# A six-stage decoder on one Trainium2 core: router weights spread to all partitions through DRAM instead of through the matrix engine

## The chip, the core and the metric

The kernel runs on one core of a Trainium2 chip. The core has TensorE (PE, matrix products), VectorE (DVE), ScalarE (ACT), GpSimd (POOL) and SyncE (SP), which here only issues transfers between DRAM and the on-chip memory. Matrix products read on-chip memory (SBUF) and write one of eight accumulation banks (PSUM, `ps0` to `ps7`). The five engines run their own instruction streams and meet at semaphores. The metric is the device time of one execution in microseconds (us).

## What is computed

`x` holds 16 blocks of 128 tokens by 256 features (called sequences or turns below). Each goes through six residual stages, each followed by a layer norm; all of it is float32.

```python
x = _layernorm(x + _L0_attn_ref(x, ...))                 # 16 heads of 16, causal
x = _layernorm(x + _L0_xattn_ref(x, ctx_2048, ctx_2048)) # causal, keys and values are the raw context
x = _layernorm(x + _L0_ffn_ref(x, ...))                  # 16 experts, gated, attention among the mixed q, k, v
x = _layernorm(x + _L1_attn_ref(x, ...))                 # 16 query heads, 4 key heads, causal
x = _layernorm(x + _L1_xattn_ref(x, ctx_2048, ctx_2048, mask, ...)) # linear attention with ReLU features
x = _layernorm(x + _L1_ffn_ref(x, ...))                  # gated FFN, 704 wide, rank-16 experts, top 2 of 8
```

The expert stage is the one that changes. Its router gives every token 16 weights `w`, and the weighted experts are summed:

```python
logits = _l2norm(x, -1) @ _l2norm(sim_matrix, 0) - sigmoid(gates)
w = softmax(masked relu(logits)) * (mask > 0)            # tokens x 16 experts
q, k, v = (einsum('ne,neh->nh', w, einsum('nc,ech->neh', x, p)) for p in (q_proj, k_proj, v_proj))
ao = causal_attention(q, k, v)
out = einsum('enh,ehc->nc', einsum('ne,nh->enh', w, ao), o_proj)
```

## The kernel before

The six stages are five in the program: A (the first two attentions, scores 0 and 1), M (the experts), C (keys, features and the feature-value product of the context), B (the two attentions of the second layer) and F (the last FFN). The 16 turns are pipelined: in one period of the steady part PE works on A of turn t-4 or t-5, M of t-5 or t-6, C and B of t-6 or t-7, and F of t-7. The order of the work is written out, as one table for each engine (`HEAD_PE`, `ORDER_PE`, `TAIL_PE` and the like for ACT, DVE, POOL and SP). `A5 pv1` in a period table is step pv1 of stage A for turn t-5; the digits behind an @ of a PE entry are its PSUM banks. An engine does its steps strictly in that order, so a step that has to wait holds up all that stands behind it on its engine.

Names that the prediction uses, by step: `A q`, `A k`, `A v` project; `A sc0`, `A sc1` are scores (16 products on 32 rows each); `mk` adds the causal mask and `mx` takes maxima on DVE, `ex` are the exponentials on ACT; `tp` turns the probabilities on DVE in 32 by 32 blocks (line 1192), ten instructions of 32 partitions x 512 for one set; `pv` sums the values (line 604), `pj` projects out. `A rT` transposes the softmax sums. `M xT`, `M lg`, `M rt` are the transposed input, the router's product and its 16-element arithmetic on DVE. `M e.0` to `M e.7` (line 699) are the expert products, 32 matmuls of 128x384 in eight steps, `M o.0` to `M o.3` (line 727) the output products.

The experts need each weight `w[token, e]` as a row over tokens on all 128 partitions, tile `m_wbc` of 128 x 4 x 512. Before, this goes: DVE writes the 16 weights into a 128x128 tile `m_pT`, four in each 32-column block (`M.w4`); PE transposes it (`M wT`, line 679) and ACT copies the result to `m_p` (`M wt`); PE multiplies a 0/1 selection (`sel`) with it, 16 matmuls on 32 rows each (`M wb`, line 687), which puts each row on all partitions of four banks; ACT copies the four banks to `m_wbc` (`M wc.0` to `.3`, line 941). POOL then makes `m_wx` = `m_wbc` x `m_xT` (`M wx.n`, line 1109), each of which feeds the four matmuls of `M e.n`. `m_wx` has two buffers.

Ahead of the tables stands a preamble block: SP loads the first turn, DVE, PE and POOL normalise the router's matrix `simn` (column norms by a ones matrix, line 455, power -1/2 on POOL, line 464) and transpose the value bias (line 458). Then SP issues the expert weights (8 loads, 6 MB, and `wmo`, 2 MB) and the seven loads of context weights, and goes on to its table.

## Time and profile before

| | us |
|---|---|
| median of 3 runs | 1337.76 (1336.77 to 1339.54) |
| the profiled execution's own time | 1335.51 |
| its span, first to last instruction | 1333.7 |
| PE busy | 1219.1 (91%) |
| DVE busy | 1001.4 (75%) |
| ACT busy | 713.0 (53%) |
| POOL busy | 457.9 (34%) |

The chain of work that ended last is PE for 86% of the span. In the slices of 33 us PE is far from full only in the first four and somewhat at the end; in the middle it repeats a period of 75.2 us in which it has work for all but 1.3 us. So in the middle any instruction taken off PE counts, as far as nothing else is late; in the head what counts is the chain of waits.

### The profile page before, as it was taken

To read this page: it belongs to the slowest core of one execution; us is meant where nothing else is said; L and a number is where in the kernel's file an instruction comes from. 1 tells how busy PE (TensorE), PEld (TensorE's weight loads), DVE (VectorE), ACT (ScalarE), POOL (GpSimd) and SP (SyncE) were. 2 spreads that over 40 slices of the span, in tenths; PEclk is the share of its full clock that TensorE was granted. 3 is DMA by queue.
4 is the path that set the end of the run, shared out by engine and by line. 5 is a ranking of instruction groups with operands and counts; after the bars stand their busy time and mean duration, and the time that the engine had idled before them with its cause. 6 is when DMAs were issued, how large, how long until landed. Compare 5 with 4: busy or idle time off the path is not lost.

```text
span 1333.7 us, 26088 instructions
## 1 busy us (share of the span) xinstructions
PE 1219.1 (91%) x9434; PEld 942.9 (71%) x9434; DVE 1001.4 (75%) x2231; ACT 713.0 (53%) x2575; POOL 457.9 (34%) x581
## 2 busy tenths in 40 slices
PE   2249799999999999999999999999999999999977
PEld 1136678686877778686877768687877868676855
DVE  3455778888787888888787888888787888776353
ACT  2134536566584746566584746556484646555342
POOL 1014142334243342434243342435244333425222
PEclk8559799999999999999999999999999999999988
DMA  8800000000000000000000000000000000000000
GB/s 283 221 8 10 8 5 18 1 17 5 17 6 9 14 5 17 1 17 6 17 5 8 15 5 17 1 17 5 17 5 5 18 5 5 1 5 1 5 0 9
DMA packets 60031, 27.87 MB, mean 21 GB/s; under 512 B 45952, under 2 KB 57984, under 8 KB 59904
## 3 DMA queue, kind: packets, MB, share of 16 engines
q1 hardware_dynamic: 59904, 26.20, 7.4%
q8 instruction: 77, 1.26, 0.4%
q14 instruction: 50, 0.41, 0.1%
HBM read 24.09 MB, written 2.10 MB: 20 GB/s over the span
## 4 chain that ended last, share of the span: by engine, by line
PE 86%; DVE 7%; ACT 3%; SPq 2%; issue 2%; POOL 0%; DMA 0%; DVEq 0%; ACTq 0%; POOLq 0%
PE ps L699 25%; PE ps L727 8%; PE ps L584 7%; PE ps L856 7%; PE ps L578 7%; PE ps L866 6%; PE ps L594 4%; PE ps L604 4%; DVE probsT L1192 4%; PE ps L876 4%; PE ps L569 3%; PE ps L879 3%; PE ps L817 2%; SPq L471 2%; PE ps L687 1%
## 5 line engine op out<-in xcount | busy, mean ns | idle before, releaser
L699 PE MATMUL ps<-wmoe,m_wx 128*128 128x384 f32 x1024 | 345.4, 491 | 0.1
L699 PEld LDWEIGHTS ps<-wmoe,m_wx 128*128 128x128 f32 x1024 | 192.1, 191 | 127.5 <-issue 7.4
L1192 DVE STREAM_TRANSPOSE probsT<-a_probs 32x512 f32<-32x512 f32 x320 | 224.4, 701 | 8.7 <-ACT a_probs L948 2.7
L1109 POOL TENSOR_TENSOR m_wx<-m_wbc,m_xT 128x512 f32<-128x512 f32 x128 | 161.8, 1269 | 189.1 <-PE ps L699 173.5
L948 ACT ACTIVATE a_probs<-a_probs,a_nmax 128x128 f32<-128x128 f32 x512 | 197.2, 388 | 13.7 <-DVE a_nmax L1180 13.7
L1131 POOL TENSOR_TENSOR f_gu<-f_gu 128x384 f32<-128x384 f32 x96 | 94.0, 998 | 132.4 <-ACT f_gu L1032 132.4
L727 PE MATMUL ps<-wmo,m_wbc 128*128 128x256 f32 x512 | 115.7, 380 | 0.0
L1084 POOL TENSOR_TENSOR a_ve<-a_mv,eps 128x1 f32<-128x1 f32 x32 | 6.1, 189 | 319.0 <-DVE a_mv L1166 319.0
L1192 DVE STREAM_TRANSPOSE probsT<-b_probs 32x512 f32<-32x512 f32 x160 | 112.3, 702 | 2.2
L727 PEld LDWEIGHTS ps<-wmo,m_wbc 128*128 128x128 f32 x512 | 96.0, 190 | 12.7 <-POOL m_wbc L1116 0.2
L856 PE MATMUL ps<-f_xT,wgu 128*128 128x128 f32 (+1 forms) x768 | 100.4, 282 | 4.8 <-ACT f_gu L1027 3.8
L1174 DVE TENSOR_TENSOR a_probs<-ps,mask 128x512 f32<-128x512 f32 x128 | 84.2, 683 | 26.3 <-PE ps L594 26.0
L948 ACT ACTIVATE b_probs<-b_probs,b_nmax 128x128 f32<-128x128 f32 x256 | 99.0, 389 | 0.4
L856 PEld LDWEIGHTS ps<-f_xT,wgu 128*128 128x128 f32 (+1 forms) x768 | 91.9, 188 | 10.1 <-ACT f_gu L1027 4.2
L948 ACT ACTIVATION_READ_ACCUMULATOR a_probs<-a_probs,a_nmax 128x1 f32 x512 | 96.6, 189 | 0.0
L866 PE MATMUL ps<-f_rm,wb 128*128 128x256 f32 (+1 forms) x384 | 94.2, 383 | 0.7 <-DVE f_rm L1368 0.7
L1116 POOL TENSOR_TENSOR m_wbc<-m_wbc,m_aoT 128x512 f32<-128x512 f32 x64 | 79.6, 1273 | 37.8 <-ACT m_aoT L941 37.8
L977 ACT ACTIVATE m_qkv<-ps 128x128 f32<-128x128 f32 x16 | 4.4, 277 | 161.1 <-PE ps L699 161.1
L1180 DVE TENSOR_REDUCE a_nmax<-a_probs 128x4 f32<-128x512 f32 x128 | 83.7, 678 | 1.4
L1376 DVE TENSOR_TENSOR f_gu<-ps,f_gu 128x512 f32<-128x512 f32 x96 | 65.7, 685 | 23.2 <-PE ps L866 17.0
L866 PEld LDWEIGHTS ps<-f_rm,wb 128*128 128x128 f32 (+1 forms) x384 | 65.6, 181 | 10.6 <-DVE f_rm L1368 1.2
L876 PE MATMUL ps<-f_gu,wad 128*128 128x256 f32 x192 | 61.3, 401 | 1.2 <-POOL f_gu L1131 1.2
(246 smaller groups left out, 2286.6 us busy)
## 6 DMA issues: line engine op xcount, KB each, us to landing
wmoe<-in_moe_qkv SPq DMA_DIRECT2D x8, 768.0 KB, 11.6
a_xq<-in_x SPq DMA_DIRECT2D x64, 32.0 KB, 2.3
a_cq<-in_ctx SPq DMA_DIRECT2D x64, 32.0 KB, 2.2
a_xin<-in_x SPq DMA_DIRECT2D x16, 128.0 KB, 2.3
a_cx<-in_ctx SPq DMA_DIRECT2D x16, 128.0 KB, 2.1
wmo<-in_moe_o SPq DMA_DIRECT2D x1, 2048.0 KB, 20.5
out<-f_res SPq DMA_DIRECT2D x16, 128.0 KB, 1.7
wgu<-in_f_gu SPq DMA_DIRECT2D x1, 1408.0 KB, 7.7
```

The costliest lines, as they stand in the source:

```text
L578: mm = nc.tensor.matmul(b[:, m * P:(m + 1) * P], w[:, c, o + m * P:o + (m + 1) * P], src[:, c, :], start=(c == 0), stop=(c == KC - 1))
L584: mm = nc.tensor.matmul(b[:, 0:n], src[:, c, :], w(c), start=(c == 0), stop=(c == KC - 1))
L699: mm = nc.tensor.matmul(b[:, 0:3 * H0], M.wx[:, n % RING, j * P:(j + 1) * P], wmoe[:, c, G * g + j, :], start=(n == 0 and j == 0), stop=(n ...
L727: mm = nc.tensor.matmul(b[:, 0:D], M.wbc[:, g, j * P:(j + 1) * P], wmo[:, G * g + j, :], start=(g == 0 and j == 0), stop=(g == G - 1 and j ...
L856: mm = nc.tensor.matmul(b[0:w, m * P:(m + 1) * P], wgu[:, c, o:o + w], F.xT[:, c, :], start=(c == 0), stop=(c == KC - 1))
L866: mm = nc.tensor.matmul(b[0:w, m * 2 * P:(m + 1) * 2 * P], wb[:, o:o + w], xam[:, m, :, :], start=True, stop=True)
L876: mm = nc.tensor.matmul(ha[:, 0:2 * P], wad[0:w, f, :], g3(f)[:, 1:3, :], start=(f == 0), stop=(f == FC - 1))
L948: a = nc.scalar.activation(p, p, ACT.Exp, bias=S.nmax[:, 4 * j + n:4 * j + n + 1], accum_out=S.rsum[:, h:h + 1])
L1109: nc.gpsimd.tensor_tensor(M.wx[:, n % RING, :].rearrange("p (j t) -> p j t", j=G), M.wbc[:, g, :].rearrange("p (j t) -> p j t", j=G), M.xT ...
L1131: nc.gpsimd.tensor_tensor(g3(f), g3(f), u3(f), ALU.mult).then_inc(F.h_sb, 1)
L1174: nc.vector.tensor_tensor(S.probs[:, j, :].rearrange("p (h k) -> p h k", h=4), bank(step, j)[:, :].rearrange("p (h k) -> p h k", h=4), mas ...
L1192: v = nc.vector.transpose(probsT[cols, :, :].rearrange("p g (h q) -> p (g h) q", q=P)[:, :, rows], S.probs[rows, :, :].rearrange("p g (h k ...
```

## The change

The matrix product that spreads the router's weights goes, with its four ACT copies, its selection matrix `sel` and the tile layout of four weights in each 32 columns. Now the 16 weights are a plain 128x16 tile, the transpose gives 16 rows (`M.wT`, 16x128), SP stores them to an 8 KB DRAM tensor `gate` (step `M ws`), waits for the store, and loads them back four times, each time four rows as one row of 512 to all 128 partitions (step `M wb`, now on SP). The first two loads share a semaphore, and so do the last two; POOL's `M wx.0` waits for the first pair.

The preamble loses its PE and POOL part. The column norms are now taken in the first turn's `A pv0`, the power in `A n0`, the scaling in `A nm0`; the value bias is transposed ahead of `A v` and copied on DVE ahead of `A va`. In the first turn's A and the last turn's B the probabilities are turned in two halves of two banks, 20 instructions of half width instead of ten, and the first half waits only for its two banks. SP issues the second turn's quadrant loads ahead of the expert and context weights. And all tables are new.

```diff
-FROM, TO = 7, 19
+FROM, TO = 7, 18
...
-A1 v@6 | A1 q@1 | A1 k@5 | M0 xT@3 | M0 lg@5 | M0 wT@0 | M0 wb@2061 | A1 sc0@7325 | M0 e.0@4 | M0 e.1 | M0 e.2
+A0 v@0 | A0 q@1 | A0 k@7 | A0 sc0@6405 | A0 rT@3 | C0 k@6 | C0 v@0 | A0 pv0@2 | A0 pj@3 | A0 xT@4 | A0 sc1@5241
...
+M5 wb | A3 lc | A2 lq | C4 lm | A3 lx | M4 ws | F7 st
...
-        M.w4, M.wT = M.pT, M.p
+        M.w16, M.wT = M.pT[:, 0:E0], M.p[0:E0, :]
+        gate = nc.dram_tensor("gate_weights", (E0, P), F32, kind="Internal").ap()
...
+                    if A.turn == 1:
+                        moe_weights()
+                        context_weights()
+
+                def m_weights_stored():
+                    sp.wait_ge(M.wT_sb, nth(M.wT_sb, 1))
+                    sp.dma_start(gate, M.wT).then_inc(M.w_st, 16)
+
+                def m_weights_spread():
+                    sp.wait_ge(M.w_st, nth(M.w_st, 16))
+                    if M.turn:
+                        sp.wait_ge(M.mo_ps, nth(M.mo_ps, 0))
+                    for g in range(G):
+                        load(M.wbc[:, g, :], gate[G * g:G * g + G, :].rearrange("e t -> (e t)").unsqueeze(0).broadcast_to([P, BANK]), M.w_ld[g // 2])
...
-                moe_weights()
-                context_weights()
...
+                    if A.turn == 0:
+                        for c in range(KC):
+                            nc.tensor.transpose(b[:, D + c * P:D + (c + 1) * P], bv0[:, c * P:(c + 1) * P], ident)
...
+                    if A.turn == 0:
+                        for c in range(KC):
+                            nc.tensor.matmul(b[:, D:D + E0], ones, simsq[:, c, :], start=(c == 0), stop=(c == KC - 1))
...
-                def m_weights_spread():
-                    pe.wait_ge(M.wT_sb, nth(M.wT_sb, 1))
-                    b = [opened("M wb", M.wbc_sb, g + 1, g) for g in range(G)]
-                    for j in range(G):
-                        for g in range(G):
-                            r = slice(32 * g, 32 * g + 32)
-                            mm = nc.tensor.matmul(b[g][:, j * P:(j + 1) * P], sel[r, j, :], M.wT[r, :],
-                                                  start=True, stop=True, tile_position=(32 * g, 0))
...
-                    "M wc": lambda g: copied(M.wbc[:, g, :], bank("M wb", g)[:, :], M.wb_ps, g + 1, M.wbc_sb),
...
+                    if A.turn == 0:
+                        pool.wait_ge(norm_sb, 1)
+                        nc.gpsimd.tensor_tensor(simr[:, :], simr[:, :], neg_half16[:, :], ALU.pow).then_inc(inverse_sb, 1)
...
-                    pool.wait_ge(M.wbc_sb, nth(M.wbc_sb, g + 1))
+                    pool.wait_ge(M.w_ld[g // 2], nth(M.w_ld[g // 2], 32))
...
+                    alone = (S is A and S.turn == 0) or (S is B and S.turn == SEQS - 1)
+                    dve.wait_ge(S.prob, nth(S.prob, G * k + 2 * half + 2 if alone else G * k + G))
```

Three places of the new order. The first is PE in the steady part from the last FFN products ahead of the router's transpose to the first expert product. Before (line 679 is `M wT`, 687 `M wb`, 856, 866, 876 and 879 the FFN's steps `F b`, `F l` and `F d`, 594 `A sc0`, 699 `M e`):

```order
L679 MATMUL ps<-cst,m_pT 128x128
L856 MATMUL ps<-f_xT,wgu 64x128 x4
L866 MATMUL ps<-f_rm,wb 64x256 x2
L687 MATMUL ps<-m_p,sel 128x128 x16
L876 MATMUL ps<-f_gu,wad 128x256
L879 MATMUL ps<-wd,f_gu 128x256
L876 MATMUL ps<-f_gu,wad 128x256
L879 MATMUL ps<-wd,f_gu 128x256
L876 MATMUL ps<-f_gu,wad 128x256
L879 MATMUL ps<-wd,f_gu 128x256
L594 MATMUL ps<-a_xT,a_qe 128x128 x4
```

and now (698 is `M wT`, 874 `F l`, 586 `A k`, 592 `A v`, 884 and 887 `F d`, 602 `A sc0`, 707 `M e`):

```order
L698 MATMUL ps<-cst,m_pT 16x128
L874 MATMUL ps<-f_rm,wb 128x256 x2
L874 MATMUL ps<-f_rm,wb 64x256 x2
L586 MATMUL ps<-a_xT,wqkv 128x128 x4
L592 MATMUL ps<-wqkv,a_xT 128x256 x2
L884 MATMUL ps<-f_gu,wad 128x256
L887 MATMUL ps<-wd,f_gu 128x256
L884 MATMUL ps<-f_gu,wad 128x256
L887 MATMUL ps<-wd,f_gu 128x256
L602 MATMUL ps<-a_xT,a_qe 128x128 x4
```

The sixteen spreading products are gone, and `F l.4`, `A k` and `A v` have moved from ahead of the transpose to behind it, so more of PE's work lies between the transpose and the first expert product, while the transpose comes earlier in the period.

The second is SP in the head, behind the preamble. Before (L471 is the helper that issues a load):

```order
L471 DMA wmoe<-in_moe_qkv 128x1536 x8
L471 DMA wmo<-in_moe_o 128x16x256
L471 DMA xqk<-in_x_qk 128x2x512
...
L471 DMA xf<-in_x_f 128x2x128
L471 DMA a_xq<-in_x 32x8x32 x4
L471 DMA a_cq<-in_ctx 32x8x32 x4
L471 DMA a_cx<-in_ctx 128x256
```

and now:

```order
L465 DMA a_xq<-in_x 32x8x32 x4
L465 DMA a_cq<-in_ctx 32x8x32 x4
L465 DMA wmoe<-in_moe_qkv 128x1536 x8
L465 DMA wmo<-in_moe_o 128x16x256
L465 DMA xqk<-in_x_qk 128x2x512
...
L465 DMA xf<-in_x_f 128x2x128
L465 DMA a_cx<-in_ctx 128x256
```

The second turn's quadrants no longer queue behind the weights; in exchange the weights are issued after these eight loads, which wait for the first turn's transposes on DVE.

The third is PE in the first expert turn. Before (the row of line 604 here is `A1 pv0`, line 594 on `c_cxT` is `A1 sc1`, 578 on `c_cxT` `C0 k`):

```order
L699 MATMUL ps<-wmoe,m_wx 128x384 x28
L569 MATMUL ps<-cst,a_x 128x128 x2
L604 MATMUL ps<-probsT,a_va 32x128 x16
L699 MATMUL ps<-wmoe,m_wx 128x384 x4
...
L578 MATMUL ps<-c_cxT,xqk 128x128 x4
...
L594 MATMUL ps<-c_cxT,a_qe 128x128 x4
...
L727 MATMUL ps<-wmo,m_wbc 128x256 x16
```

and now (707 is `M e`, 612 `A1 pv0`, 602 `A1 sc1`, 735 `M o`):

```order
L707 MATMUL ps<-wmoe,m_wx 128x384 x12
L577 MATMUL ps<-cst,a_x 128x128 x2
L612 MATMUL ps<-probsT,a_va 32x128 x16
...
L602 MATMUL ps<-c_cxT,a_qe 128x128 x4
...
L707 MATMUL ps<-wmoe,m_wx 128x384 x12
...
L735 MATMUL ps<-wmo,m_wbc 128x256 x16
L612 MATMUL ps<-probsT,a_vc 32x128 x16
```

`A1 pv0` now stands behind three expert steps instead of seven, `A1 sc1` behind five of the eight instead of behind all of them, and `C0 k` has left this stretch for the first turn, where it stands ahead of `A0 pv0`.

## Rows read from the trace of the kernel before

**Rows 1.** The page's second part: PE's clock granted in 40 slices, tenths.

```profile
PEclk8559799999999999999999999999999999999988
```

**Rows 2.** The chain that ended last: start, length (us), engine, line.

```profile
96.15 19.13 PE ps L699 x56
...
160.15 14.40 PE ps L699 x40
...
236.32 10.56 PE ps L699 x32
...
1215.89 13.10 PE ps L699 x40
```

**Rows 3.** Stages: us, busy (x instructions) by engine, granted clock, DMA share, GB/s.

```profile
461.80:536.95 75.15, 73.87 (x589) 57.42 (x590) 62.55 (x138) 44.59 (x163) 28.40 (x36) 1.00 0.05 10
```

**Rows 4.** Timeline of PE in one steady period: start, us, instruction, idle before.

```profile
434.29 0.44 PE L569 MATMUL ps<-cst,b_x 128*128 128x128 f32 x2 [1.03 <-DVE b_x L1170]
...
446.71 1.13 PE L584 MATMUL ps<-wqkv,a_xT 128*128 128x256 f32 x4
...
450.10 1.05 PE L578 MATMUL ps<-a_xT,wqkv 128*128 128x128 f32 x8
...
454.44 0.27 PE L679 MATMUL ps<-cst,m_pT 128*128 128x128 f32 x1
...
456.53 1.17 PE L687 MATMUL ps<-m_p,sel 32*128 32x128 f32 x32
457.63 0.70 PE L876 MATMUL ps<-f_gu,wad 128*128 128x256 f32 x2
```

**Rows 5.** Timelines of ACT and POOL there: spread copies, first products for the experts.

```profile
457.85 1.05 ACT L941 ACTIVATE m_wbc<-ps 128x512 f32<-128x512 f32 x2
...
459.01 2.49 POOL L1109 TENSOR_TENSOR m_wx<-m_wbc,m_xT 128x512 f32<-128x512 f32 x2
```

**Rows 6.** Timeline of DVE in the same period.

```profile
430.25 3.54 DVE L1192 STREAM_TRANSPOSE probsT<-a_probs 32x512 f32<-32x512 f32 x5
433.82 0.41 DVE L1170 TENSOR_SCALAR b_x<-m_x,m_mv,m_rstd 128x256 f32<-128x256 f32 x1
434.15 0.16 DVE L1343 TENSOR_REDUCE f_one<-ps 128x1 f32<-128x8 f32 x1
...
453.17 0.23 DVE L1270 TENSOR_SCALAR m_pT<-m_sm,m_one 128x16 f32<-128x16 f32 x1
```

**Rows 7.** DMA issues: tile, count, KB each, median us to landing.

```profile
out<-f_res SPq DMA_DIRECT2D x16, 128.0 KB, 1.7
...
wqkv<-in_w_qkv SPq DMA_DIRECT2D x1, 768.0 KB, 4.7
...
wo<-in_w_o SPq DMA_DIRECT2D x1, 256.0 KB, 2.9
```

**Rows 8.** Timeline of all engines in the head.

```profile
11.98 5.35 SPq L471 DMA_DIRECT2D wmoe<-in_moe_qkv  x8
12.03 0.45 DVE L1210 STREAM_TRANSPOSE a_xT<-a_xq 128x256 f32<-128x256 f32 x1 [0.61 <-PEq L389]
...
42.82 0.45 DVE L1210 STREAM_TRANSPOSE a_xT<-a_xq 128x256 f32<-128x256 f32 x1 [18.25 <-DMA a_xq<-in_x]
...
51.75 1.94 PE L604 MATMUL ps<-probsT,a_va 128*32 128x128 f32 x32 [4.66 <-DVE probsT L1192]
```

**Rows 9.** Timelines of PE, and DVE's second turning, in the head.

```profile
70.58 7.16 DVE L1192 STREAM_TRANSPOSE probsT<-a_probs 32x512 f32<-32x512 f32 x10 [2.66 <-ACT a_probs L948]
...
124.63 0.50 PE L594 MATMUL ps<-c_cxT,a_qe 32*128 32x128 f32 x8 [0.93 <-ACT a_qo L1001]
...
142.91 1.94 PE L604 MATMUL ps<-probsT,a_vc 128*32 128x128 f32 x32
...
153.59 0.48 PE L679 MATMUL ps<-cst,m_pT 128*128 128x128 f32 x1 [1.83 <-DVE m_pT L1270]
```

**Rows 10.** Timeline of DVE near the end.

```profile
1275.85 7.16 DVE L1192 STREAM_TRANSPOSE probsT<-b_probs 32x512 f32<-32x512 f32 x10
```

More of the change, by code:

```diff
@@ L51 @@
+A1 rT@2 | A1 pv0@6 | A1 pj@4 | M0 e.3 | A1 xT@7 | M0 e.4 | A1 sc1@1472 | M0 e.5 | M0 e.6 | M0 e.7 | M0 qkT@1 | M0 s@6
+M0 pT@5 | M0 ao@4 | M0 o.0@0 | M0 o.1 | M0 o.2 | M0 o.3 | A1 pv1@1 | C0 fk@3207 | A1 oT@1 | A2 q@2 | C0 kv@6 | M1 xT@7
+M1 lg@3 | B0 xT@4 | B0 q@4 | B0 v@1 | M1 wT@3 | B0 k@6 | B0 sc@5340 | A2 v@5 | A2 k@7 | A2 sc0@1760 | M1 e.0@2
+M1 e.1 | B0 rT@3 | M1 e.2 | M1 e.3 | M1 e.4 | B0 pv@0 | M1 e.5 | A2 rT@7 | M1 e.6 | B0 pj@3 | M1 e.7 | A2 pv0@0
+M1 qkT@1 | B0 xT4@6 | A2 pj@7
 """
@@ new lines @@
+M14 e.6 | M14 e.7 | A15 pv0@1 | M14 qkT@7 | B13 xT4@6 | A15 pj@4 | B13 q4@0 | C14 k@3 | B13 fq@5421 | C14 v@0
+A15 xT@2 | M14 s@6 | B13 nd@4 | A15 sc1@2167 | M14 pT@5 | B13 oT@4 | M14 ao@2 | B13 pj4@0 | M14 o.0@5 | M14 o.1
+M14 o.2 | F13 xT@7 | C14 fk@4061 | M14 o.3 | F13 b.0@2 | F13 b.1@0 | F13 r@31 | F13 b.2@4 | A15 pv1@6 | C14 kv@0
+A15 oT@2 | B14 xT@3 | F13 rT@6 | B14 q@5 | B14 v@7 | B14 k@3 | F13 l.0@4 | F13 l.1@3 | M15 xT@2 | F13 l.2@4
+B14 sc@6571 | M15 lg@4 | F13 b.3@0 | F13 l.3@4 | F13 b.4@6 | F13 b.5@2 | M15 wT@5 | F13 l.4@3 | F13 l.5@5 | F13 d.0@71
@@ L673, in m_logits @@
                 def m_logits():
+                    if M.turn == 0:
+                        pe.wait_ge(simn_sb, 1)
                     pe.wait_ge(M.xT_sb, nth(M.xT_sb, 1))
@@ L1244, in a_summed1, with a_normed0 @@
                     statistics(A, A.x, 2)
+                def a_normed0():
+                    normed(A, A.x, A.x, 1)
+                    if A.turn == 0:
+                        dve.wait_ge(inverse_sb, 1)
+                        nc.vector.tensor_tensor(simn[:, :, :], simn[:, :, :],
+                                                simr[:, :].unsqueeze(1).broadcast_to([P, KC, E0]), ALU.mult).then_inc(simn_sb, 1)
                 def a_normed1():
```

297 lines of the change are left out of this document (145 added, 152 removed).

## The prediction, made before the changed kernel was run

> **What bounds the kernel now.** I read the page first. The granted clock is low in the first five slices, nearly full in all others and a little under it in the last two [rows 1], so the run has a head, a long middle and an end. Then the chain of waits: the first expert product starts at 96.15 for turn 0, at 160.15 for turn 1, at 236.32 for turn 2 and at 1215.89 for turn 15 [rows 2]. Between, a stage view shows one period: 75.15 us, PE busy 73.87 of them, full clock, the next engine, DVE, 62.55 [rows 3]. So in the middle PE bounds, with 1.28 us idle, of which 1.03 is one wait, `B xT` for the normed rows of DVE [rows 4]. In the head PE is bound by waits: in the first turn DVE waited 18.25 us for the second turn's quadrants, which had queued behind the weights, before it turned the first turn's probabilities [rows 8]. The reader is to see three different prices: in the middle a PE instruction costs its time, in the head only a link of the chain does.
>
> **Middle: what goes.** The sixteen spreading products take PE from 456.53 to 457.63, 1.10 us a turn [rows 4]. The four ACT copies (1.05 us for two) [rows 5] go with them; ACT is busy 44.59 of 75.15 [rows 3], so they are worth nothing by themselves.
>
> **Middle: what is added.** A chain: transpose, ACT copy, store, wait, two loads, POOL's first product. From the transpose's start: 0.27 for it [rows 4], about 0.3 for a copy of 16x128 (two of 128x512 took 1.05, so at most 0.5) [rows 5], 0.1 for the hops: SP can issue at 0.7. The trace has no store of 8 KB; one of 128 KB lands after 1.7 us [rows 7], and I take that: 2.4. The loads are 256 KB each, for which a plain load took 2.9; below it is bounded by 1.7, above, for the pair, by one load of 768 KB, 4.7 [rows 7]. Nearest is 2.9, and the second is issued about 0.6 later (eight loads took 5.35) [rows 8]: landed at 5.9. POOL's first product is half of 2.49 [rows 5]: `M e.0` can start at 7.2. The other end, from 4.7 for the pair: 8.4.
>
> The cover: from the transpose (454.44) to `M e.0` (461.80: three periods of 75.16 behind 236.32 [rows 2]) [rows 4] PE had 7.36 us of work. Out of it go the spreading 1.10 and `F b.5`, which is 0.9; in come `F l.4`, `A k` and `A v`, each near 0.9 (the last two show 1.05 and 1.13 with their overlap [rows 4]): 8.1. So `M e.0` has 0.9 us of slack, and at the upper price about 0.3 of wait. SP is free for it: the transfers queued behind the waiting store are an output store and loads for later turns, issued a period ahead; what would wait with SP is the load of the context and of quadrants, none of which is needed within 20 us. POOL does `A xb` between the last FFN gate and the first product, which ends before the loads land.
>
> This is where a rule speaks against the change. Rows say 1.7 for the store and 2.9 for a load [rows 7]. The Trainium skill ("DMA: Bandwidth & Descriptors", section "Anatomy of one DMA") gives about 2.0 us fixed for a transfer plus its bytes over 436 GB/s, mostly the confirmation of the write, and warns that this is "a surprisingly long delay" where the target is DRAM. By its formula the store is 2.0 and the second load 2.6, as an estimate 5.2 us against my 5.2 from rows, so the formula alone changes nothing. Its warning for DRAM as the target is not borne out by the store row.
>
> **Middle: what moves.** `B xT` waited 1.03 for DVE, where five turning instructions (3.54 us) stand between the expert sum and the norm [rows 6]. Now `F b.0` (0.9) stands ahead of `B xT`, but DVE does `F lg` (two small instructions, the first 0.16, about 0.4 with their gaps) ahead of the norm [rows 6]. Wait left: 1.03 - 0.9 + 0.4 = 0.5 to 0.6. The router's transpose had 1.04 us slack (its input was done at 453.17 + 0.23, it started at 454.44) [rows 4, 6]. PE now reaches it with 2.8 less work ahead and `F b.5` more, 1.9 earlier, and DVE has two steps fewer ahead of the router, about 1.1: slack 0.2, so between no wait and 0.6; I take 0.2. Other steps whose neighbours changed (`pv1`, `B pv`) I give 0.1 to 0.2. A period: -1.10 - 0.45 + 0.2 + 0.3 = -1.0. Ends: all new waits at once, -0.1; no wait anywhere, -1.10 - 1.03 = -2.1.
>
> **Head, first turn.** SP starts the weights only when DVE has turned the first context: `A v` with two transposes ends near 14.2, two copies and a turn (0.45 [rows 8]) make 15.5, four loads at 0.67 make 18.1, which is 6.1 later than 11.98. Before, quadrants next in line behind the context weights were there at 42.8, 30.8 after the first weight was issued [rows 8], so the context weights now land near 48. `C0 k` waits for them and stands on PE ahead of `A0 pv0`. The turned probabilities are ready by 36, the 18 us wait of DVE is gone, but PE's wait takes its place: 48 + 3.7 for `C0 k` and `C0 v` (0.9 each at full clock, doubled at half) + 0.7 for the column norms: `A0 pv0` at 52.5 against 51.75 [rows 8], +0.8. The halved turning: the ten instructions took 7.16 us after 6.3 of exponentials [rows 9]. Now the first ten start 3.1 earlier, but there are twenty; a half-width one is not in the trace, between 0.35 (half of 0.72) and 0.72, and nearest is 0.45 for 128x256 [rows 8]: 9.0 in all, so it ends 1.3 earlier (ends: 3.1 earlier, 4 later). The power on POOL (once, about 3 us) runs beside `A sc1`. `A1 k` moves behind the router's product, -1.0, and the DRAM chain is 7.2 where transpose to expert product took about 6: +1.2. Turn 0's `M e.0`: 0.8 - 1.3 - 1.0 + 1.2 = -0.3, call it 96.
>
> **Head, second turn.** Before, `A1 sc1` came at 124.63 and `A1 pv1` 18.3 later, at 142.91 [rows 9], with the whole softmax and turning between. Now `A1 sc1` comes after five expert steps (10.56 for 32 instructions, eight to a step, 2.6 each [rows 2], 12.9) and 6.5 for `A1 pv0`, `pj`, `xT` and a wait for the first turning: 115.5. Turned at 133.8. PE's own work to there, eight steps 20.6, small ones 3.6, waits 2, the expert attention 5, outputs 7, is 38.3: 134.3. So `A1 pv1` at about 134.5, 8.4 earlier. From there the chain to turn 1's `M e.0` is as before but for transpose to product, 160.15 - 153.59 = 6.6 [rows 2, 9] against 7.2 and a router that waits behind `C0 kb`: 1.4 lost. Turn 1's `M e.0` 7 earlier.
>
> **End.** Only turn 15's `B` changes in kind: 20 half turns start 3.1 earlier and take 9.0 against 7.16 [rows 10]: -1.3.
>
> **Sum.** Head -7.0; turn 1 to 2, eleven periods and two more to turn 15, 14 at -1.0, -14.0; end -1.3: -22.3. The profiled execution took 1335.51 us (span 1333.7), so 1313.2; on the median of the runs, which is 2.25 above it, 1315.5.
>
> **Rivals.** (a) The middle reaches its floor: all waits go, -2.1 a period, 14 x 1.1 = 15.4 more: 1300. For: PE's other waits were 0.25 in a period. Against: `F lg` ahead of the norm. (b) The head gives nothing: the context weights, now 6 us later, hold `C0 k` and with it all of turn 0, or half turns cost 0.72: turn 1's product back at 160: 1322.5. For: `C0 k` stands ahead of `A0 pv0`. Against: the 8.4 us come from turn 1's order. (c) The loads come late but not fatally: the pair as 4.7 plus 0.6 of issue, so 1.8 later: past the 0.9 slack in 14 turns, and in full in two, 14 x 0.9 + 3.6 = 16.2: 1331.7. (d) Slower: a round trip through DRAM with 128 readers of one row of 2 KB. Place: `M wx.0` on POOL waits for the pair, `M e.0` waits for POOL, and PE stands. A delay d beyond my 5.2 costs 14 (d - 0.9) + 2 d; it eats the 22.3 us at d = 2.2, that is when store and pair take 7.4 us. At d = 3.2 it is 14 x 2.3 + 6.4 = 38.6: 1354. For: no such load is in the trace. Against: queue and engines are empty there (DMA share 0.05 [rows 3]), and rows of 2 KB are no smaller than those of other loads.
>
> **How the numbers follow.** Forecast 0.55, own range 1308 to 1323 (a period at -0.5 to -1.5); (a) 0.16, (b) 0.15, (c) 0.07, (d) 0.07. The range 1300 to 1332 leaves out (d) and part of (a) and (c). A measurement tells 0.2% (2.7 us) from no change. Faster: forecast, (a), (b) and most of (c), 0.90; within 0.2% a rest of (c), 0.03; slower (d), 0.07.
>
> **What would show it.** Right: a period of 74.1 us with PE waits at `B xT` of 0.5 and little before `M e.0`; store near 1.7, loads near 2.9; `C0 k` waiting until near 48; first expert products at 96 and 153. Wrong: a wait of PE for POOL `m_wx` at the first product of each turn (c, d); turn 1's product at 158 or later (b); PE idle under 0.3 a period (a); DVE taking over as what PE waits for at `B pv` or the router's transpose.

## The result: 0.24% faster, and where the rest stayed

The kernel before took 1338.53 us (median of 12 runs beside it), the changed one 1335.22, a ratio of 0.9976 with an interval of [0.9967, 0.9984]. Forecast were 1315.5 us and a range from 1300 to 1332: the time lies outside, above it. The direction was right, the size was not: 3.3 us came of 22.3.

The page of the changed kernel, its first two parts and the chain (engine, busy us, share; then tenths in 40 slices; then shares of the chain that ended last):

```profile
span 1333.0 us, 25084 instructions
...
PE 1203.7 (90%) x8922; PEld 923.4 (69%) x8922; DVE 997.5 (75%) x2258; ACT 673.2 (51%) x2507; POOL 458.5 (34%) x581
...
PEclk8669999999999999999999999999999999999988
...
PE 55%; DVE 27%; ACT 9%; issue 5%; SPq 2%; DMA 1%; POOL 1%; DVEq 0%; ACTq 0%; POOLq 0%
...
m_wbc<-gate_weights SPq DMA_DIRECT2D x64, 256.0 KB, 3.7
```

PE is busy 15 us less, as it should be without the spreading products. But of the chain it now has 55%, where it had 86%; DVE and ACT have come in. In one line: the work went off PE, and the chain that ends last now runs in good part over the others.

A stage view (us, busy by engine, clock, DMA share, GB/s) of one middle period, the answer to [rows 3], and of the end, from the first expert product of turn 15:

```profile
456.69:532.06 75.37, 73.08 (x558) 56.51 (x558) 61.74 (x139) 42.45 (x158) 28.47 (x37) 1.00 0.09 24
...
1212.08:1333.00 120.92, 100.61 (x581) 76.21 (x580) 55.24 (x140) 40.25 (x133) 34.40 (x43) 0.90 0.01 4
```

PE's busy time fell from 73.87 to 73.08, and its idle time rose from 1.28 to 2.29: the period is 0.2 longer than before. The end took 120.9 against 117.9. By the first expert product of a turn, after against before (both from the plain timeline):

| | before | after | gained so far |
|---|---|---|---|
| turn 0 | 96.1 | 94.4 | 1.7 |
| turn 1 | 160.1 | 156.0 | 4.1 |
| turn 2 | 236.3 | 230.6 | 5.7 |
| turn 15 | 1215.8 | 1212.1 | 3.7 |
| end | 1333.7 | 1333.0 | 0.7 |

These are two single executions, and their tenths are not to be trusted too far. Runs below with the same head have turn 0's product anywhere from 93.7 to 96.0 and turn 1's from 155.5 to 157.1. And in each execution a few short stretches of PE run at half clock, the lower of the two levels that are granted, and not always the same ones. The kernel before has one in its middle: one period takes 76.65 us and not 75.17, at a granted clock of 0.98, because 24 products behind the wait at `B xT` take 4.47 us, where in the period ahead they take 2.84. Of the 12 executions of the changed kernel two took 1331.2 and 1331.3 us, at a mean granted clock of 0.966 and 0.965, the other ten 1333.9 to 1336.5, at 0.959 to 0.964. So a difference of 1.5 to 4 us in the whole can be one or two such stretches (an estimate from the 1.5 us that this one costs).

So three questions: why the middle gave nothing, why the head gave 5.7, and what the end lost. The waits of PE in the middle period, from its timeline (start, us, instruction, idle before it and what ended it), against the one of [rows 4]:

```profile
470.60 1.08 PE L612 MATMUL ps<-probsT,b_va 128*32 128x128 f32 x32 [0.51 <-issue]
487.01 1.13 PE L592 MATMUL ps<-xv,c_cxT 128*128 128x256 f32 x4 [0.19 <-ACT b_probs L1022]
505.20 0.44 PE L577 MATMUL ps<-cst,b_x 128*128 128x128 f32 x2 [0.51 <-DVE b_x L1182]
516.97 0.50 PE L602 MATMUL ps<-b_xT,b_qe 32*128 32x128 f32 x8 [0.33 <-DVE f_gu L1401]
523.99 0.28 PE L698 MATMUL ps<-cst,m_pT 128*16 128x128 f32 x1 [0.39 <-DVE m_pT L1296]
```

Five waits where there was one: `B pv` for its turned probabilities, `C v` for a bank, `B xT` for the norm, `B sc` for a bank, `M wT` for the router. None is at `M e.0`: the trip through DRAM is not among them.

### The profile page after: what moved, and what is told of

Read it like the earlier page. It is cut to its first block, busy times and chain, and to the rows that moved or that the text cites. A ratio compares the mean times of both kernels' runs of the same rounds, so it can differ in the third digit from the quotient of the medians.

```text
span 1333.0 us, 25084 instructions
## 1 busy us (share of the span) xinstructions
PE 1203.7 (90%) x8922; PEld 923.4 (69%) x8922; DVE 997.5 (75%) x2258; ACT 673.2 (51%) x2507; POOL 458.5 (34%) x581
## 4 chain that ended last, share of the span: by engine, by line
PE 55%; DVE 27%; ACT 9%; issue 5%; SPq 2%; DMA 1%; POOL 1%; DVEq 0%; ACTq 0%; POOLq 0%
DVE probsT L1207 12%; PE ps L707 11%; PE ps L735 7%; PE ps L592 6%; PE ps L586 6%; PE ps L874 5%; PE ps L864 5%; ACT b_probs L955 4%; PE ps L602 3%; PE ps L577 3%; DVE a_nmax L1192 3%; PE ps L612 2%; PE ps L825 2%; SPq L465 2%; DVE b_probs L1186 1%
## 5 line engine op out<-in xcount | busy, mean ns | idle before, releaser
L1207 DVE STREAM_TRANSPOSE probsT<-a_probs 32x512 f32<-32x512 f32 (+1 forms) x340 | 227.7, 670 | 5.4 <-ACT a_probs L955 0.6
L735 PE MATMUL ps<-wmo,m_wbc 128*128 128x256 f32 x512 | 123.1, 392 | 2.6 <-issue 1.8
L1207 DVE STREAM_TRANSPOSE probsT<-b_probs 32x512 f32<-32x512 f32 (+1 forms) x170 | 113.9, 670 | 8.4 <-ACT b_probs L955 6.0
```

What stands on the lines that cost most here:

```text
L735: mm = nc.tensor.matmul(b[:, 0:D], M.wbc[:, g, j * P:(j + 1) * P], wmo[:, G * g + j, :], start=(g == 0 and j == 0), stop=(g == G - 1 and j ...
L1207: v = nc.vector.transpose(probsT[cols, banks, :].rearrange("p g (h q) -> p (g h) q", q=P)[:, :, rows], S.probs[rows, banks, :].rearrange(" ...
```

## Experiments on the middle

**Is it the trip?** The changed kernel with no store and no loads; POOL waits for the copy of the turned weights only and multiplies what stands in the tile, which is set once at the start.

```diff
-                    pool.wait_ge(M.w_ld[g // 2], nth(M.w_ld[g // 2], 32))
+                    pool.wait_ge(M.wT_sb, nth(M.wT_sb, 1))
```

> The changed kernel in its own order, without the store and the loads of the weights: GpSimd waits for the copy of the turned weights only and multiplies by a constant set at the start (that part is left out). Theory one (the trip is fully hidden in the middle, the order behind the transpose costs, not the trip): the period stays at 75.2 to 75.4, only turn 0 gains up to 3 us, the whole 1330 to 1335 (0.994 to 0.997 of before). Rival (the trip or its traffic costs the 1.2 us a period that the forecast is short of): period 74.1 to 74.4, the whole 1317 to 1322.

Measured: 1335.27 us, 0.9988 [0.9973, 1.0004], period 75.36. Store, wait and loads cost the middle nothing; there they are hidden to a hundredth. Nor did the head keep what turn 0 gained, where PE does wait 5.62 us for the rows. Without the trip turn 0's product came at 90.22 and not 94.36. Then PE stood 5.87 us at `A1 pv0` for A1's turning, with `pv0`, `pj` and eight expert products behind at half clock, and turn 1's product came at 160.36, 4.35 later than with the trip. Rivals (c) and (d) of the prediction fall.

**Was PE's spreading time on the path at all?** The kernel before, in its old order, with the spreading products and copies left out and `m_wbc` set once at the start: `| M5 wb@7152` out of the order of PE, `| M5 wc.0 | M5 wc.1` and the like out of ACT's.

> The kernel before in its old order, with the spread left out: no spread products on PE, no copies m_wbc<-ps on ACT, and the weights multiplied are a constant set at the start (that part of the computation is left out; the wait for the turned weights stays). Theory one (PE's spread products were on the path, the new order gives their time back elsewhere): the period falls by the 1.10 us of products and wait, from 75.16 to 73.9 to 74.2, and the whole to about 1321 (0.987). Rival (the loop through VectorE and ScalarE closes at 75 us whatever PE does): period 75.0 to 75.2, the whole 1336 to 1339.

Measured: 1327.06 us, 0.9929 [0.9907, 0.9951], period 74.98. In the period, of 1.10 us of products 0.18 came out: the rival's figure. The whole was neither theory's: 10.6 us less, where the rival has nothing and the first theory 16. Half of it is the head. Turn 0's product came at 91.43 and not 96.08, because from the transpose to it there are now 2.42 us and not 5.95, and turn 1's came at 154.90, 5.2 earlier. So spreading cost the head of the old kernel more than its whole middle. In the period PE is busy 1.00 less:

```profile
455.84:530.82 74.98, 72.87 (x558) 56.33 (x558) 61.84 (x139) 42.67 (x158) 28.41 (x36) 1.00 0.05 10
```

and its waits in the timeline are these:

```profile
503.31 0.44 PE L570 MATMUL ps<-cst,b_x 128*128 128x128 f32 x2 [1.04 <-DVE b_x L1171]
526.21 0.70 PE L877 MATMUL ps<-f_gu,wad 128*128 128x256 f32 x2 [0.59 <-POOL f_gu L1132]
530.82 1.53 PE L700 MATMUL ps<-wmoe,m_wx 128*128 128x384 f32 x4 [0.36 <-DVE f_rmT L1383]
```

The old wait of 1.04 stands, and two new ones make 0.95. The first is at `F d.3`, the very instruction that stood behind the spreading products [rows 4, last line]. Its input is the fourth FFN gate on POOL. In the trace of before that was already to be read, in POOL's timeline:

```profile
456.14 2.90 POOL L1131 TENSOR_TENSOR f_gu<-f_gu 128x384 f32<-128x384 f32 x3 [5.02 <-ACT f_gu L1032]
```

Three gates, the first done at 457.1; PE reached `F d.3` at 457.63. The slack was 0.5, and 1.10 were taken away ahead of it. The second new wait, at `M e.0`, is put down to DVE; what slack stood there was not read.

**What does the place cost that covers the trip?** The changed code with the order of before, spreading taken out, store and loads put into SP's order.

> The changed kernel's code (weights through DRAM, new first turn) with the order of PE, ACT, DVE and POOL of the kernel before, the spread products and copies taken out of it. PE has 6.2 us of work between the transpose of the weights and the first expert product there; I worked out 7.2 us for transpose, store, load and first product of POOL. Theory one: PE waits about 1.0 us at the first expert product of a turn, the period is 75.0 to 75.2 and the whole 1334 to 1339: the old order without cover keeps nothing. Rival (the trip is shorter than worked out or its wait is absorbed by the VectorE loop): no such wait, period 74.1 to 74.4, the whole about 1322.

Measured: 1365.85 us, 1.0207 [1.0161, 1.0252], steps of 76.3 to 78.6. The wait is there, but 2.20 and not the 1.0 worked out, for one hop of the chain was missing in my sum:

```profile
459.69 0.27 PE L683 MATMUL ps<-cst,m_pT 128*16 128x128 f32 x1
...
468.89 3.77 PE L692 MATMUL ps<-wmoe,m_wx 128*128 128x384 f32 x6 [2.20 <-POOL m_wx L1106]
```

```profile
461.49 0.32 SPq L516 DMA_DIRECT2D gate_weights<-m_p  x1
461.86 0.86 SPq L532 DMA_DIRECT2D out<-f_res  x1
463.45 1.75 SPq L450 DMA_DIRECT2D m_wbc<-gate_weights  x4
```

From transpose to product 9.2 us: 1.8 until SP stores (ACT does other work ahead of the copy), 2.0 until it loads, 4.1 until POOL has the rows. So the trip needs more cover than the old order has; free in one place, the same trip costs 2.6 a period in the other (77.6 in the mean of turns 2 to 15 against 75.0).

**And what is PE's time worth behind the transpose in the new order?** Ten products of the identity (results overwritten) ahead of `F l.4`:

```diff
+                    if f == 4:
+                        for _ in range(10):
+                            nc.tensor.matmul(b[:, 0:P], ident, ident, start=True, stop=True)
```

> The changed kernel with ten products of the identity with itself (128 columns each, results overwritten) ahead of the feed-forward's step l.4 on PE, in every turn: about 1.1 us of PE time behind the transpose of the weights, as the spreading products were. Loop theory (transpose, l.4 and l.5, keys, values, key copy, exponentials, turning, and on around to the next transpose is one closed loop, with PE waiting 2.2 us a period in other places): the period grows by all of it, from 75.37 to 76.3 to 76.5, the whole 16 to 18 us slower, 1352 (1.010 of before). Rival (PE's own busy time closes the period or is absorbed by its 2.2 us of waits): period 75.4 to 75.6, the whole under 1340.

Measured: 1364.09 us, 1.0217 [1.0193, 1.0242], period 77.57. I had sized the ten at 1.1 us; the trace has them as 20 instructions from 532.88 to 535.17, 2.3 us. The period grew by 2.20, all of them, and the waits of `B pv`, `C v`, `B xT`, `B sc` and `M wT` stood at 0.51, 0.19, 0.51, 0.30 and 0.39, as without them. None of it vanished into the 2.3 us in which PE idles. So this place is on a loop that closes the period, and the change put `A k` and `A v` there; no run adds as much in another place, to show that it would vanish there. The chain of waits of the changed kernel shows what follows them:

```profile
527.81 0.45 PE ps L592 x2
...
528.34 0.63 ACT a_xT L971 x2
...
528.99 1.28 ACT L955
...
530.28 4.74 ACT b_probs L955 x24
...
535.04 0.27 DVE b_rsum L1213
...
536.32 2.45 DVE a_nmax L1192 x4
538.78 0.61 DVE probsT L1207
```

Value products, key copy, a table load, the exponentials of B, B's sums, the attention's four maxima, and only then B's turning, which ends at 545.9, 13.8 us after `M e.0`; before it was 12.6 (467.19 + 7.16 - 461.80). What makes the 1.2 stands in DVE's timeline:

```profile
535.04 0.25 DVE L1213 RECIPROCAL b_rsum<-b_rsum 128x16 f32<-128x16 f32 x1 [0.81 <-ACT b_probs L955]
535.33 1.07 DVE L1214 COPY b_xT<-b_rsum 128x256 f32<-128x256 f32 x1
```

DVE waits 0.81 for the last exponential, for which in the kernel before it does not wait; the copy takes 1.07, where before it took 0.29; and two small instructions of the FFN (`F z`, 0.7) now stand there too. Against that the masks start 1.0 earlier. So the cover, by way of the exponentials, is behind 0.8 of it at most; that moving `A k` and `A v` is what costs is read from the chain and not shown by a run of its own.

**Shortening that loop, piece by piece.** First nm ahead of lg on DVE, as it was before (`M6 nm | F7 lg`), which takes the wait at `B xT`:

> The changed kernel with one pair swapped in VectorE's order of the 11 middle periods: the normalised output of the expert layer (nm) ahead of the router logits of the feed-forward (lg), as in the kernel before. PE waits 0.51 us for nm at B xT in every period. Theory one (a closed loop through VectorE: nm, B's scores, its exponentials, its turning, and on to the next nm): the two instructions of lg, 0.37 us, come off the loop, period 75.37 to about 75.0, the whole 4 us below the changed kernel (0.9947 of before). Rival (the loop does not pass there): period 75.3 to 75.4, the whole as the changed kernel (0.9976).

Measured: 1330.84 us, 0.9953 [0.9938, 0.9968], period 75.22: 0.15, not 0.37, since `A pv1` now waited 0.42. Eleven periods are 1.7 of the 4.4 us; from turn 14's product to the end this execution took 194.2 us and the changed kernel's 196.9, with the same tables there (see the end, below). Then the maxima moved round B's turning:

```diff
-F7 z | B6 rr | A4 mx0.0 | A4 mx0.1 | A4 mx0.2 | A4 mx0.3 | B6 tp.0 | B6 tp.1
+F7 z | A4 mx0.0 | A4 mx0.1 | B6 rr | B6 tp.0 | A4 mx0.2 | A4 mx0.3 | B6 tp.1
```

> The changed kernel with nm ahead of lg in the middle periods, as the run before, and one more edit of VectorE's order: the attention's four maxima (A mx0) no longer stand between B's inverse sums and B's turning; two stand ahead of the sums, where VectorE waits 0.81 us for the last exponential, two between the halves of the turning. Loop theory: the turning begins 2.4 to 2.6 us earlier and ends 1.2 us earlier, PE's waits of 0.51 us at B pv and 0.12 at A rT go, and the period falls from 75.22 by 0.4 to 0.6 to 74.6 to 74.8; the whole about 1325 (0.991 of before). Rival (the attention's exponentials, now given their last maxima later, take the place): period 75.1 to 75.3, the whole as before this edit, 0.995.

Measured: 1330.51 us, 0.9949 [0.9933, 0.9964], period 75.02: 0.2, half of what was expected. The whole hardly moved, as here the part from turn 14's product on took 196.4 again. The wait at `B pv` went and a new one came, `A rT` for the sums:

```profile
544.94 0.44 PE L577 MATMUL ps<-cst,a_x 128*128 128x128 f32 x2 [0.55 <-DVE a_x L1214]
```

On that, two edits from the same place. `B k` ahead of `A pv1` on PE:

> The kernel of e5 with B's key products ahead of the attention's second values on PE in the middle periods, where PE waits 0.41 us for the first half of the attention's turning. Loop theory: the wait goes or shrinks, period 0.3 to 0.4 below that of e5, the whole another 4 us lower (0.988 of before). Rival (VectorE's turning closes the loop, PE only waits elsewhere): period as e5 within 0.1.

Measured: 1331.77 us, 0.9951 [0.9937, 0.9965], period 75.04: a miss; the wait moved to `A oT` (0.51 for ACT). And `A4 rr0 | A3 xt | A3 ct` in the place of `A3 xt | A3 ct | A4 rr0`:

> The kernel of e5 with the attention's inverse sums (A rr0) ahead of the two small turnings of the next turn's inputs (xt, ct) on VectorE in the middle periods. In e5 PE waits 0.55 us for these sums turned (A rT). Theory (each wait of PE is on one closed loop): the wait goes, period 75.02 to 74.5 to 74.7, the whole 4 us below e5 (0.992). Rival (the freed time turns up as another wait, as in the two edits before): period 74.9 to 75.0.

Measured: 1325.20 us, 0.9909 [0.9893, 0.9926], period 74.66; the 0.55 were gone, and 0.18 of them came back at `B xT4`:

```profile
454.36:529.02 74.66, 73.01 (x559) 56.53 (x558) 61.39 (x139) 42.42 (x158) 28.35 (x37) 1.00 0.09 24
```

**Two that made it worse.** On the kernel of `B k` ahead of `A pv1`, the router's chain earlier (`M xT` ahead of `B sc` on PE, `M rt` ahead of `B mk.1` on DVE):

> The kernel of e6 with the expert layer's input turned (M xT) ahead of B's scores on PE, and the router's steps (M rt) ahead of B's second mask on VectorE, in the middle periods. PE waits 0.3 us at B's scores for a bank and 0.38 us at the transpose of the weights for the router. Loop theory: the first of these is filled, the second goes, period 0.3 to 0.5 below e6, the whole 4 to 5 us lower (0.985 of before). Rival (B's exponentials start later by the router's 3.8 us on VectorE and the turning with them): period 0 to 0.5 above e6.

Measured: 1378.60 us, 1.0304 [1.0274, 1.0334], period 78 to 81. `F d.0` (entry `d.0@72`) takes bank 7, which holds scores until `B mk.1` has read them; `mk.1` now came behind the router's 3 us, PE stood 2.94 us at `F d.0`, and the transpose behind it came 5 us after its input. A wait for a bank is not seen in the order of the steps, only in the digits behind the @.

And, on the best kernel below, ACT's table load taken into its wait (`B ex.1` ahead of `A k`, `F d.5` ahead of `A sc0` on PE, `F z` ahead of the masks on DVE):

> The kernel of e13 with ScalarE's exponentials of B's second head group (ex.1) ahead of the copy of the attention's keys (A k) in the middle periods, the last down step (d.5) ahead of the attention's scores on PE, and z ahead of the masks on VectorE. ScalarE now loads the exponential table while it would wait for the keys: the last exponential comes 0.9 us earlier, the attention's scores about 1.2 us later. Theory (the chain through B's exponentials is the tight one): period 74.66 to 74.2 to 74.4, the whole 3 to 5 us below 1309.7 (0.976 of before). Rival (the attention's scores and masks, now later, hold VectorE): period 74.6 to 75.2.

Measured: 1318.74 us, 0.9872 [0.9851, 0.9893], period 75.08 against 74.67: the rival. B's turning began 4.3 us after `M e.0`, no earlier than without the edit, and PE had a new wait of 0.35 for the keys. So earlier exponentials alone do not shorten the loop. That the chain through scores and masks of the attention is as long would explain it, but three steps were moved at once, and that is not shown.

## Experiments on the head

In the changed kernel the head's own gain is to be seen in PE's timeline, which answers [rows 8]:

```profile
35.41 2.08 PE L652 MATMUL ps<-wo,b_probs 128*128 128x256 f32 x4 [15.37 <-DVE a_x L1214]
...
47.17 2.08 PE L586 MATMUL ps<-c_cxT,xqk 128*128 128x128 f32 x8 [9.26 <-DMA xf<-in_x_f]
...
51.55 1.12 PE L612 MATMUL ps<-probsT,a_va 128*32 128x128 f32 x32
```

The first probabilities are turned at 34.8 (before about 51.7), and PE then stands in `C0 k` for the last context weight, with `A0 pv0` behind it. One edit: `C0 k | C0 v` behind `A0 sc1` on PE, the copy `C0 v` behind `A0 tp1.1` on DVE.

> The changed kernel with one edit in the head: the first turn's context products (C0 k, C0 v) stand behind the second attention scores on PE and no longer ahead of A0 pv0, and the copy of C0 v behind the second turning on VectorE. In the changed kernel the first probabilities are turned at 34.75 us and the sums at 38.3, but PE stands in C0 k until the last context weight lands at 47.17, and A0 pv0 starts at 51.55. Theory (this wait eats the head's gain): A0 pv0 starts at 38 to 39, all of turn 0 moves 12 to 13 us up, the first expert product from 94.4 to 81 to 83, and if nothing later takes it back the whole falls by 10 to 13 us, to about 1323 (0.988 of before). Rival (weights and loads bound the head: the expert and late weights still land until about 70 us and the first spread of the weights queues behind them): first expert product at 88 to 92, the whole 1330 to 1332.

Measured: 1324.58 us, 0.9895 [0.9878, 0.9912]. `A0 pv0` at 38.35, first expert product at 86.1, 8.3 up and not 12: the router now waited on DVE for POOL's inverse norm (`m_rn`, 73.85), which stood behind the masked values (3.98 us of wait for the token mask), and the mask's load behind the late weights on SP. The whole gained about 10 us: three table entries in a head of 90 us were worth three times the whole change.

What the half-width turning itself is worth:

```diff
-                    alone = (S is A and S.turn == 0) or (S is B and S.turn == SEQS - 1)
+                    alone = False
```

> The changed kernel with no turning at half width, neither in the first attention nor in the last turn. Theory (PE stands in C0 k until 47.17, so the end of the first turning at 34.8 or 36 is nothing to it; of the second turning, 20 transposes from 65.97 to 74.95 against 10 that could start at 68.3 and end at 75.5, 0.5 us is lost): as the run with only the last turn at full width, 1331.3, plus 0.5, ratio 0.996. Rival (half width brings what the first attention gained): A0 pv0 and the first expert product 1 us or more later, ratio 0.997 or more.

Measured: 1332.29 us, 0.9957 [0.9939, 0.9974]. `A0 pv0` at 51.72 against 51.55, `A0 pv1` at 75.94 against 75.05: in the first attention it is worth 0.9 us of path. With it and the last turn both undone the kernel is no slower than the changed one; the two intervals overlap a little.

## Experiments on the end

DVE's timeline of the last turning, the answer to [rows 10]:

```profile
1269.47 8.98 DVE L1207 STREAM_TRANSPOSE probsT<-b_probs 32x256 f32<-32x256 f32 x20
1278.48 0.25 DVE L1213 RECIPROCAL b_rsum<-b_rsum 128x16 f32<-128x16 f32 x1
```

The last exponential ended at 1269.96. Half width pays where it can start much earlier; here DVE was busy with maxima and FFN sums until 1269.47, so that it started 0.5 earlier and took 1.8 more. PE behind it:

```profile
1279.12 0.69 PE L577 MATMUL ps<-cst,b_xT 128*128 128x128 f32 x2 [4.01 <-DVE b_xT L1214]
1279.60 3.81 PE L864 MATMUL ps<-f_xT,wgu 128*128 128x128 f32 x16
```

PE had idled 4.01 us, and 16 products that take 2.07 at full clock took 3.81. Two edits, and then a look across the runs. The base products of turn 14's FFN (`F14 b.4@3 | F14 b.5@0`, one with another bank) ahead of `F14 d.0` on PE:

> The changed kernel with its middle as it is; in the last turns' order of PE the feed-forward's base products b.4 and b.5 of turn 14 stand right behind its l.5 and no longer between B's sums turned (B15 rT) and B's values (B15 pv); b.4 uses another bank, so that it need not wait. There PE stood idle 4.01 us and then took 3.81 us for these 16 products at half clock with the turned probabilities long ready. My reading of the end (this order cost it): B15 pv comes at 1279.6 to 1280.2 and not 1284.66, and as only B15 and turn 15's feed-forward follow, the whole falls by 4 to 5 us, to about 1330.5 (0.9940 of before). Rival (the feed-forward of turn 14, which stands ahead of xT4 in PE's order, is late next and keeps the end): 0 to 1 us, 0.9970.

Measured: 1334.82 us, 0.9977 [0.9962, 0.9992]: nothing, with the step itself right. `B15 pv` came at 1281.33, 4.3 earlier against its turn's first expert product; but the wait before it was still 3.60, the half clock now fell on `pv` (1.94), `pj` (2.08) and the down products, `xT4` was 1.4 earlier only, and the rest went into a slower `B nd` (3.43 against 1.97). And the last turning at full width again (`S is B` out of `alone`):

> The changed kernel with the turning of the last turn's probabilities (B15) at full width again (10 transposes of 32x512 in place of 20 of 32x256); the first attention stays at half width. Half width took 8.98 us and ended at 1278.45; the last exponential ended at 1269.96, so 10 at 0.72 end at about 1277.1. If the half-width turning cost the end: 1.3 us less there, the whole 1333.5 to 1334 (0.9966). Rival (PE's order behind it, or its clock, sets the end): no change, 0.9976.

Measured: 1331.28 us, 0.9958 [0.9943, 0.9973]: 3.9 us below the changed kernel by the medians, 2.4 by the two ratios, whose intervals overlap, where 1.3 were expected. The turning ended 1.2 earlier, and in this execution the products behind it came at full clock:

```profile
1277.89 0.44 PE L577 MATMUL ps<-cst,b_xT 128*128 128x128 f32 x2 [2.81 <-DVE b_xT L1214]
1278.16 2.07 PE L864 MATMUL ps<-f_xT,wgu 128*128 128x128 f32 x16
```

The stage views of 1270 to 1285 have a granted clock of 0.77 for the changed kernel and 1.00 for this one, and the end takes 117.4 us and not 120.9. It is tempting to put all 3.5 down to half width: 1.2 of its own and 1.7 as an echo in the clock. But the run with full width everywhere, from the section on the head, has the same wait of 2.81 and then the half clock:

```profile
1274.78 0.69 PE L577 MATMUL ps<-cst,b_xT 128*128 128x128 f32 x2 [2.81 <-DVE b_xT L1214]
1275.26 3.81 PE L864 MATMUL ps<-f_xT,wgu 128*128 128x128 f32 x16
```

**What the end costs with the clock alike.** The changed kernel's end has a second stretch at half clock, at `M15 o.0`, ahead of all that half width touches. The runs without the trip, with nm first and with the sums first have the same tables there and do not have it (the changed kernel, then the one without the trip):

```profile
1242.69 3.54 PE L735 MATMUL ps<-wmo,m_wbc 128*128 128x256 f32 x8
```

```profile
1245.17 1.97 PE L736 MATMUL ps<-wmo,m_wbc 128*128 128x256 f32 x8
```

Their ends take 119.3, 119.9 and 119.5 us, with the 4.01 of wait and the 3.81 of products. So 1.6 of the 3.0 lost against before are that stretch. Full width with the same 3.81 takes 118.9. With the clock alike, half width thus cost the end 0.5 to 1.0 us, about the 1.2 of the turning itself; whether the products behind it run at half clock changed from run to run. The executions say the same: the changed kernel's two fastest took 1331.2 and 1331.3, four of the five with the last turning at full width 1330.4 to 1331.3 and the fifth 1334.9. That half width makes the half clock likelier is not shown.

## A version that beats both

The maxima split, the base products earlier, the context products later and the last turning at full width, all together:

> All that helped or should: e5 (VectorE's order in the middle), e7 (base products of turn 14 earlier), e9 (context products later in the head) and e10 (last turning at full width). If the parts add up: 1330.5 for e5, less 12 for the head, less 1 to 2 for the end: about 1317 (0.984 of before). If the head's gain is taken back by loads or by the first middle turns: 1325 or more.

Measured: 1315.51 us, 0.9835 [0.9819, 0.9852]. The parts add up. In this execution the base products' edit does pay: with it and full width PE waits 2.40 at `B15 rT`, stays at full clock, and the end takes 113.4. With the sums first, `M0 rn` ahead of `C0 vm` on POOL and the first token mask ahead of the late weights on SP:

> The kernel of e11 with e12's edit (A rr0 ahead of xt and ct) and one more in the head: M0 rn stands ahead of C0 vm on GpSimd, and the first load of the token mask ahead of the late weights on SyncE. In e11 the inverse norm m_rn waits behind c_vm for that mask, which lands behind the late weights, and VectorE waits 3.61 us for it. If the parts add up: 11 middle periods 0.36 us shorter (4.0) and 2.0 to 2.3 us in turn 0, the whole 1309 to 1310 (0.979 of before). Rival (the edits eat each other, as e4 to e6 did in part): 1312 to 1315.

Measured: 1309.69 us, 0.9784 [0.9768, 0.9801]: 2.2% faster than before, between 2.0 and 2.3% by the interval. Its middle and, in the first turn, what is left to wait for:

```profile
442.53:517.21 74.68, 72.99 (x559) 56.48 (x558) 61.40 (x139) 42.46 (x158) 28.40 (x37) 1.00 0.09 24
```

```profile
82.45 7.90 PE L707 MATMUL ps<-wmoe,m_wx 128*128 128x384 f32 x16 [5.33 <-POOL m_wx L1121]
```

The same edit of the maxima in the last turns' tables:

> The kernel of e13 with the same idea in the last turns' order of VectorE: for B12 and B13 two of the attention's maxima stand between the halves of B's turning, and the small turning of the last input behind the inverse sums. If those turns are closed by the same loop: 0.3 to 0.6 us in each of two turns, the whole 0.5 to 1.2 us below e13, at the edge of what a run tells; in the trace the steps between first expert products of turns 12 to 14 fall from 75.6 to 75.9 to 75.2 to 75.5. Rival: no change.

Measured: 1312.72 us, 0.9815 [0.9798, 0.9832], a miss: there B's second half was not late, and `B12 pv` now waited 1.01.

## Why the prediction was wrong, step by step

- **Middle, what goes (-1.10).** This step failed. Its premise, a PE instruction in the middle costs its time, was taken from the one wait in the period. In the old order the same removal gave 0.18 a period; in the changed kernel PE's busy time fell by 0.79 and its waits rose by 1.01. The prediction looked at what waited, not at how much slack the next inputs had: `F d.3` had 0.5.
- **The DRAM chain.** Right in structure. Store to loads 1.36 (524.60 to 525.96) against 1.7 + 0.1, the loads 3.7 in the median against 2.9, so 0.4 less and 0.8 more; POOL started at 530.05, straight behind `A xb` and 6.1 after the transpose, where the prediction has the rows landed at 5.9. From transpose to `M e.0` PE had 8.1 us of work, as worked out, and `M e.0` had no wait in the middle. In the old order a hop was missing in the sum, ACT's other work ahead of the copy.
- **`B xT` 0.5 to 0.6, `M wT` 0.2.** Measured 0.51 and 0.39: the first right, the second forecast 0.2 too low but inside its "between no wait and 0.6".
- **Other steps 0.1 to 0.2 each, 0.3 in all.** This term was mis-sized: 0.51 at `B pv`, 0.33 at `B sc`, 0.19 at `C v` and small ones of 0.1 or so, 1.4 in all, where 0.3 and the 0.25 of small waits left from before were counted. That is 0.8 of the period's miss of 1.3 (75.37 against 74.1); 0.3 is busy time that did not go (0.79 and not 1.10), and the rest the two waits above. The loop had been checked only at the places where the change was made. `A k` and `A v` were weighed as cover and not as what ACT's exponentials stand behind.
- **Head.** `C0 k` until 48 (47.17), `A0 pv0` at 52.5 (51.55), half turns 0.45 (0.449), turn 0's product at 96 (94.4): each within 1.6; the halved turning was put at 1.3 earlier and full width is 0.9 later, but 1.6 is also inside what turn 0's product scatters from run to run, so 94.4 against 96 confirms little. Turn 1's `A pv1` was put at 134.5 and came at 138.05: the 38.3 us of PE's work between took 43.7, with output products of 9.70 where they took 7.17 before, partly at half clock, and a wait of 1.75 ahead of them. So 4.1 and not 7 at turn 1. The wait in `C0 k` was taken as given; it was the largest thing to be had.
- **End (-1.3).** Failed: 3.0 lost in this execution, 1.6 of them a stretch at half clock that has nothing to do with the step. The 3.1 us of earlier start were carried over from the head, where DVE is idle while the exponentials run; here it was busy to within 0.5 of the last one, and half width cost 1.2 on DVE. PE's clock in the last turns, worth 1.6 here and 1.7 at the products behind the turning, was in no term of the sum.

In sum, on the span: middle 15.0 of the miss (turn 2 to 15: 2.0 lost, 13.0 forecast as gain), end 4.3, head up to turn 2 2.3, together the 21.6 between -22.3 and -0.7. Stretches at half clock are in these: 1.5 in the middle of the kernel before, 1.6 between turns 14 and 15 of the changed one (76.0 us; 74.4 without the trip; the kernel before has one there too, both at a granted clock of 0.98), and 1.6 in the changed one's end.

What stays open: which chain closes the period at 74.66. PE's busy 73.0 and five waits are left, and the run with the exponentials first shows that they alone do not decide it. And what decides in which executions a short stretch of PE falls to half clock.

## What to carry to other kernels

What removing an instruction from a busy engine gives is bounded by the slack of the inputs behind it, here 0.18 of 1.10 us: before removing work, read when each of the following instructions' inputs was ready. Adding work where the loop closes costs all of it, here 2.20 of 2.3. Work moved as cover for a transfer has its own consumers; follow them once around the loop. In a head or an end, look first for an instruction that waits in order while its successor is ready. And before a gain of a few microseconds is given a cause, compare the granted clock of the stretch in every run that shares the code.

## What the runs showed of the hardware

- A half-width turn of 32x256 takes 0.449 us and one of 32x512 0.716: two halves cost 1.25 of a whole.
- The same copy on DVE, 128x256 from SBUF to SBUF, took 0.29 or over a microsecond in one period of the kernel before, by what POOL was doing:

```profile
466.98 0.29 DVE L1199 COPY b_xT<-b_rsum 128x256 f32<-128x256 f32 x1
...
475.32 1.34 DVE L1199 COPY a_x<-a_rsum 128x256 f32<-128x256 f32 x1
```

```profile
467.28 1.27 POOL L1109 TENSOR_TENSOR m_wx<-m_wbc,m_xT 128x512 f32<-128x512 f32 x1 [1.31 <-PE ps L699]
...
475.24 1.27 POOL L1109 TENSOR_TENSOR m_wx<-m_wbc,m_xT 128x512 f32<-128x512 f32 x1 [1.53 <-PE ps L699]
```

The first was over when POOL began; the second began 0.08 after POOL and ended 0.15 after it. In the changed kernel the copy of B's sums, ahead of B's turning, met POOL's product of 534.99 and took 1.07 us, where before it did not: 0.8 us ahead of the turning. The Trainium skill says so ("SBUF — State Buffer", section "Who interferes with whom"): copies and `tensor_scalar` in the two-port modes and GpSimd share a port pair, and whoever comes second blocks for the other's whole instruction. The trace agrees with it; no run here takes POOL's instruction away.
- A store of 8 KB to DRAM was confirmed so fast that SP issued the loads 1.36 us after it, less than the 1.7 for 128 KB [rows 7]. The Trainium skill ("DMA: Bandwidth & Descriptors", section "Anatomy of one DMA") has a fit with about 2.0 us fixed, for transfers that GpSimd issues, and the prediction set it beside its rows; these are issued by SyncE, and for them the measurement decides.
- A load of one row of 2 KB to 128 partitions, 256 KB, landed after 3.7 us in the median, a plain one of that size after 2.9 [rows 7].
- PE's clock: the same wait in the same place was followed by either level. Behind 2.81 us of idle the 16 products took 2.07 us in one kernel and 3.81 in another; behind 4.01 us they took 3.81 in the changed kernel and in most of the others that share this code, and 2.95 in the one with the maxima split. Half clock also came behind a wait of only 1.04 us, in one period of the kernel before and not in the one ahead of it (4.47 against 2.84 us for 24 products), and cost that period 1.5 us.
